# Pairwise feature products: where and when the second tile of x is loaded

**Profiler page.** How to read it: one execution, slowest core, us unless ns; L and a number is a source line. 1 busy time by engine, 2 the same in 40 slices (tenths; PEclk the granted TensorE clock), 3 DMA queues, 4 the chain that set the end, 5 groups by cost and what they waited for, 6 DMA issues and landing times.

```text
span 104.0 us, 499 instructions; the slowest of 8 cores (102.4 to 104.0 us)
## 1 busy us (share of the span) xinstructions
PE 24.2 (23%) x160; PEld 20.1 (19%) x160; DVE 70.8 (68%) x66; ACT 11.6 (11%) x29; POOL 0.7 (1%) x6
## 2 busy tenths in 40 slices
PE   0289999999920000000000000000000000000000
PEld 0158888888920000000000000000000000000000
DVE  0029999999999999999999999999990000000000
ACT  4133244443320000000000000000000000000000
POOL 2000000000000000000000000000000000000000
DMA  2999999999999999999999999989989999999860
GB/s 47 265 265 369 413 367 357 325 347 360 357 366 351 358 356 357 343 351 340 368 351 375 346 376 358 384 294 384 377 301 400 372 317 356 362 348 362 321 268 13
DMA packets 3170, 34.66 MB, mean 333 GB/s; under 512 B 352, under 2 KB 480, under 8 KB 1888
## 3 DMA queue, kind: packets, MB, share of 16 engines
q1 hardware_dynamic: 3168, 34.64, 95.5%
HBM read 2.13 MB, written 32.51 MB: 333 GB/s over the span
## 4 chain that ended last, share of the span: by engine, by line
DVE 56%; DMA 16%; issue 1%; DVEq 1%; SPq 0%
DVE products L250 56%; DMA out<-products 9%; DMA W_x_sb<-x 6%; DVEq L87 1%; SPq L139 0%
## 5 line engine op out<-in xcount | busy, mean ns | idle before, releaser
L250 DVE TENSOR_TENSOR products<-xw_sb,x_sb 128x1984 f32<-128x1984 f32 (+30 forms) x31 | 35.3, 1214 | 0.0
L250 DVE TENSOR_TENSOR products<-xw_sb,W_x_sb 128x896 f32<-128x896 f32 (+27 forms) x30 | 31.1, 1115 | 0.0
L183 PE MATMUL xw_ps<-W_x_sb,xT_sb 64*128 64x64 f32 x124 | 15.4, 424 | 0.0
L183 PEld LDWEIGHTS xw_ps<-W_x_sb,xT_sb 64*128 64x128 f32 x124 | 13.9, 325 | 2.6 <-issue 2.3
L250 DVE TENSOR_TENSOR products<-xw_first,W_x_sb 128x960 f32<-128x960 f32 (+3 forms) x5 | 4.6, 964 | 7.1 <-PE xw_first L183 5.9
L213 ACT COPY xw_sb<-xw_ps 128x256 f32<-128x256 f32 (+2 forms) x18 | 5.3, 346 | 9.6 <-PE xw_ps L183 9.6
L206 ACT COPY xT_sb<-xT_ps 128x512 f32<-128x512 f32 (+2 forms) x10 | 5.0, 501 | 8.1 <-PE xT_ps L169 8.1
L169 PE MATMUL xT_ps<-identity,W_x_sb 128*128 128x128 f32 x16 | 4.7, 435 | 4.8 <-DMA W_x_sb<-W_x 4.3
L169 PE MATMUL xT_ps<-identity,x_sb 128*128 128x128 f32 x16 | 4.5, 433 | 0.0
L169 PEld LDWEIGHTS xT_ps<-identity,W_x_sb 128*128 128x128 f32 x16 | 2.8, 214 | 5.3 <-issue 4.3
L169 PEld LDWEIGHTS xT_ps<-identity,x_sb 128*128 128x128 f32 x16 | 2.9, 216 | 0.5
## 6 DMA issues: line engine op xcount, KB each, us to landing
out<-products SPq DMA_DIRECT2D x1, 4480.0 KB, 24.2
out<-products SPq DMA_DIRECT2D x1, 4352.0 KB, 25.6
out<-products SPq DMA_DIRECT2D x2, 2112.0 KB, 13.5
out<-products SPq DMA_DIRECT2D x1, 4160.0 KB, 21.0
out<-products SPq DMA_DIRECT2D x1, 2880.0 KB, 18.0
out<-products SPq DMA_DIRECT2D x1, 2368.0 KB, 13.1
out<-products SPq DMA_DIRECT2D x1, 2240.0 KB, 14.7
out<-products SPq DMA_DIRECT2D x1, 1568.0 KB, 9.9
```

Of the source, the lines that this page charges most:

```text
L183: done = nc.tensor.matmul(to, xT_sb[s % 2][rows, m, :], W_sb[rows, :], start=True, stop=True)
L250: last = nc.vector.tensor_tensor(products[:, place:place + n, :], one.to_broadcast([LANES, n, E]), x_sb[t][:, j:j + n, :], ALU.mult)
```

**Timings so far.**

| what | before |
|---|---|
| time, median of 3 runs | 106.25 us (105.55 to 106.83) |
| span of the profiled execution, slowest core | 104.0 us (cores 102.4 to 104.0) |
| DVE busy | 70.8 us (68%) |
| PE busy | 24.2 us (23%) |
| ACT busy | 11.6 us (11%) |
| granted TensorE clock, all cores | 1.000 (2.4 GHz) |

**Task.**

```
x:   (2048, 32, 64) float32        W: (64, 64) float32
i_idx, j_idx = triu_indices(32, k=1)            # 496 pairs i < j
xw  = einsum('bfe,ed->bfd', x, W)
out = xw[:, i_idx, :] * x[:, j_idx, :]          # (2048, 496, 64) float32
```

**Patch.** The load of tile 1 leaves SP's queue. ACT issues it on its own queue after it has copied the last projections of tile 0 (step 5). So that it does not wait for itself, TensorE does the projections of step 5 ahead of the first transposes of tile 1 (step 6), and ACT copies in the same order. All else stays.

```diff
--- before.py
+++ after.py
@@ -78,6 +78,8 @@
     steps += [(t, f, GROUP) for t in range(TILES) for f in range(0, F, GROUP)][1:]
     assert sum(FIRST_STEPS) == GROUP and FIRST_STEPS[0] == 2
 
+    last_steps = {max(s for s, step in enumerate(steps) if step[0] == t): t for t in range(TILES - 1)}
+
     def step_of(t, f):
         return next(s for s, (tile, f0, n) in enumerate(steps) if tile == t and f0 <= f < f0 + n)
 
@@ -139,7 +141,7 @@
             sp.dma_start(W_x_sb[:, 0:1 + FIRST_LOAD, :], W_x).then_inc(x_landed[0][0], 16)
             for t in range(TILES):
                 for n, (start, end) in enumerate(loads[t]):
-                    if (t, n) == (0, 0):
+                    if (t, n) == (0, 0) or t > 0:
                         continue
                     sp.dma_start(x_sb[t][:, start:end, :], x_tiles[t, :, start:end, :]).then_inc(x_landed[t][n], 16)
 
@@ -189,9 +191,13 @@
             project(0)
             transpose(1)
             for s in range(1, len(steps)):
+                if s in last_steps:
+
+                    project(s)
                 if s + 1 < len(steps):
                     transpose(s + 1)
-                project(s)
+                if s not in last_steps:
+                    project(s)
 
         @block.scalar
         def _(act):
@@ -213,12 +219,21 @@
                     last = nc.scalar.copy(xw_sb[t][:, f0 + odd:f0 + n:2, :], xw_ps[s % 2][odd][:, 0:n // 2, 0:E])
                 last.then_inc(xw_copied, 1)
 
+            def load_tile(t):
+                for n, (start, end) in enumerate(loads[t]):
+                    act.dma_start(x_sb[t][:, start:end, :], x_tiles[t, :, start:end, :]).then_inc(x_landed[t][n], 16)
+
             copy_xT(0)
             copy_xT(1)
             for s in range(1, len(steps)):
+                if s in last_steps:
+
+                    copy_xw(s)
+                    load_tile(last_steps[s] + 1)
                 if s + 1 < len(steps):
                     copy_xT(s + 1)
-                copy_xw(s)
+                if s not in last_steps:
+                    copy_xw(s)
 
         @block.vector
         def _(dve):
```

**After the run.** Change in run time: +2.8%.

| what | before | after |
|---|---|---|
| time, median of 4 runs | 105.9 us | 108.87 us (108.51 to 109.61) |
| ratio, 95% interval | | 1.0283 (1.0243 to 1.0323) |
| span of the profiled execution | 104.0 us (cores 102.4 to 104.0) | 107.8 us (cores 104.6 to 107.8) |
| first tile's load landed, DVE goes on | 7.74 us | 6.62 us |

The account below looks back on a forecast made before the run. The prediction took DMA bytes over rate plus idle time as the bound. With bytes unchanged, about 1.3 us of added idle time (bounds 0.4 to 2.1) on the kernel before, then 106.25 us, led to 107.5 us, range 106.2 to 108.7.

Parts of the forecast that it names:

- The end is set by bytes over rate and idle DMA time: Whole kernel: DMA bytes, 32.51 MB written and 2.13 MB read, over about 357 GB/s, plus idle time; DVE runs ahead.
- The engines stand idle between the first loads and the second chunk: Before the second chunk's stores: end 2.1 us later, or 0.4 us if the first tile lands 1.7 us sooner; 1.3 taken.
- two bounds: Loss at the front: between 0.4 and 2.1 us, depending on how much sooner the first tile lands.
- The second chunk's data: First stores: DVE waits until 7.74 us, takes about 0.8 us, then 1.8 us to data, so about 10.3 us.
- the sum: Kernel before: second tile's load lands at 10.55 us, then 32.51 MB of stores without a gap to about 101.5 us.
- After, that 1.05 MB costs 2.9 us among the stores instead.: Middle of the stores: the second tile's moved load costs 2.9 us there; total bytes stay as they are.
- The other side: Two queues overlap better, 3% over some 20 us, winning 0.6 us; first tile 1.7 us sooner: 106.0 us; no chance given.
- The load lands before 30 us: Second tile's load on ACT's queue: issued near 17 us, landed before 30 us, long before DVE reaches that tile.
- The way: Whole kernel: slower by over 1% had chance 0.54, within 1% 0.35, faster by over 1% 0.11.
- the forecast of 1.25 us more: Whole kernel: 107.5 us forecast, against the 106.25 us that stood for the kernel before then.

Follow-up runs that it names:

- the first four experiments: Against before: load left out, 104.32 us; extra late read, 109.98 us. Against the changed kernel: late load in stores' queue, 109.41 us; ACT's load early, 106.62 us.

**Why the prediction was wrong.**

The main cause of the 3.0 us is two losses of DMA time. First, with the second tile's load gone from the front, the sixteen DMA engines are less than half busy between 6 and 9 us (a share of 0.36 to 0.48 over the cores, against 0.92 on the slowest core before). With the load left out altogether the kernel took 104.32 us, only 1.66 us less than before, where its 1.05 MB are worth 2.95 us at the stores' steady 355 GB/s; 1.3 us are lost. Second, a read in the midst of the stores costs more than its bytes: from that kernel to the changed one it is 4.55 us, 1.6 us more than 2.95. These two shares add up to the whole by construction, so their sum proves nothing. What shows the second loss by itself is the same 1.05 MB read late in addition, in the kernel before with its early load kept: 4.0 us, 1.05 us more than the bytes. By the mean span of all eight cores, which varies less, the first loss is 1.7 us and the second 1.1 us, in both comparisons (4.0 us for the late load, 4.0 us for the extra read). So the first loss is 1.3 to 1.7 us and the second 1.0 to 1.6 us.

Point by point:

- *The end is set by bytes over rate and idle DMA time; computation has slack.* Right. DVE was fed without a break until 60 us, and TensorE's wait of 12.23 us for the late load moved nothing: DVE took up the second tile only near 42 us.
- *The engines stand idle between the first loads and the second chunk, 2.1 us, or down to 0.4 us if the first tile lands sooner; taken: 1.3 us.* Right in kind. The first tile landed at 6.62 in place of 7.74 us, and 1.3 to 1.7 us were lost. That the size agrees is partly luck: 1.3 us was about the middle of two bounds, and the terms behind it were off. The second chunk's data were put at 10.3 us, which with the first tile 1.1 us sooner makes 9.2 us; its store was issued at 7.54 us and its first packet came at 8.39 us. And the sum let the kernel before end at 101.5 us, with all its stores behind 10.55 us; the store packets began at 9.07 us, and the last store, issued at 78.0 us, landed 25.6 us later, at 103.6 us.
- *"After, that 1.05 MB costs 2.9 us among the stores instead."* This step failed. It priced the late load by its bytes at the stores' rate alone, and put the loss beside them at nothing. The late load cost 4.0 us by the mean of the cores and 4.55 us by the slowest core. From 18 to 24 us the changed kernel moved 1.24 MB instead of 2.02 MB with its DMA engines busy. The extra read of the same size, added to the kernel before with nothing idle, cost 4.0 us; it made the same dent, and so did one at 43 us, between 44 and 50 us (3.7 us by the time, 3.9 us by the mean span).
- *The other side: reads and writes on two queues overlap better, 3% faster over 20 us.* The sign was wrong. Together they ran at 160 to 229 GB/s. It is not the second queue: with the late load in the stores' own queue the kernel took 109.1 us, a ratio of 1.031. Nor is it ACT's queue or the order of work: with the load issued by ACT at 4.54 us it took 106.62 us, 0.6 us above before.
- *The load lands before 30 us, long before DVE needs it.* Right: 28.84 us, needed near 42 us.

The way was forecast right, slower; the forecast of 1.25 us more had one of the two losses. With the second, of 1.0 to 1.6 us, it would have been 2.3 to 2.9 us more, where 3.0 were measured.

The two losses reach every core, but not alike. The mean span of all cores grew by 2.75 us, from 103.18 us (the kernel before, as timed beside the first four experiments) to 105.93 us; on cores 0, 2, 4 and 6 from 103.3 to 106.5 us, on cores 1, 3, 5 and 7 from 103.1 to 105.3 us. In each of the four executions of the changed kernel the slowest core was one of the first group. Since the slowest core is the time, this is where the last 0.2 to 0.3 us may come from; no run isolates it.

The Trainium skill, page HBM Reference, section Specifications (TRN2), says that the two cores of a pair share about 716 GB/s, 358 each, and that one core streaming alone measures about 425. The trace agrees with the first number over long stretches (355 to 357 GB/s), with all eight cores storing; no run here has one core alone. By that share a late load would cost 1.05 / 0.358 = 2.9 us, an estimate from that page; measured were 4.0 us and more.

Open stays why a read slows the stores. That it does is shown for reads issued at 16 to 19 us, in ACT's queue and in the stores' own, and for one at 43 us in ACT's; whether it is the memory behind the pair of cores or the DMA engines, no run tells apart. In every run all eight cores issue the read at the same place of their work; whether a read by one core alone would cost less is untested.

**What to carry to other kernels.**

Where the DMA engines are the limit, ask for every moved transfer not only what it delayed but what time it filled: a load in front of the first stores can be cheap, as it runs while there is nothing to store. Don't price a load among saturated stores by its bytes alone; here 1.05 MB cost 3.7 to 4.6 us instead of 2.95 us, and a quarter of it 1.2 to 1.5 us instead of 0.74 us. The choice of queue made no gain here, and a DMA busy share of 1.0 doesn't say that the engines move bytes at their rate: read the GB/s beside it.

**What the hardware showed that was not expected.**

- The dent begins before the first packet of the read is recorded. In the changed kernel the load was issued at 16.4 to 16.9 us; its first packet is recorded at 19.0 to 19.3 us on cores 0, 2, 5 and 7, and at 22.8 to 23.1 us on cores 1, 3, 4 and 6: one of each neighbouring two (0 and 1, 2 and 3, ...) is early. At the program's start it is 1.0 to 1.1 us from issue (0.74 us) to first packet (1.7 to 1.9 us). Meanwhile it is the store packets that last longer: those of 6,912 bytes took 572 ns in the mean on core 6, and 319 ns before on core 0.
- After each dent the rate rose well above the steady 355 GB/s for some microseconds: in the changed kernel all eight cores had 431 to 444 GB/s in the stretch from 26 to 30 us (428 in the median when packets are counted in proportion), and with the read at 43 us the median was 420 from 56 to 59 us. The Trainium skill, page DMA: Bandwidth & Descriptors, section Bandwidth, puts the ceiling of the ports to SBUF at 435 GB/s and that of HBM at about 358 per core; the stretches after a dent come close to the first, on all cores at once. The first stores, from 9 to 14 us, are above the steady rate too (394 to 400 GB/s, in the kernel before as well).
